# Four small moves in a MetaFormer block kernel: two token transposes, a split copy, four normalisations and one bias add

## The chip, the cores and the metric

The kernel runs on one core of a Trainium2 chip. The metric is the device time of one execution in microseconds (us), as the median of several runs; lower is better. Engines are named as the profile names them: PE is the matmul engine (TensorE), PEld its weight loads, DVE the VectorE, ACT the ScalarE, POOL the GpSimd, SP the SyncE that issues most transfers.

## The reference

The input x is 2 images of 128 channels by 1024 positions. Two blocks follow each other, both with a residual sum:

```
x = x + conv(ln_c(x))            # attention by optimal transport, per image
    q, k, v = 1x1 conv of ln_c(x);   negC = q k^T / sqrt(d)            (1024 x 1024)
    u    = logm - logsumexp(negC, rows)
    vpot = logm - logsumexp(negC + u, columns)
    out  = exp(negC + u + vpot) @ v
t = t + ffn(ln_t(t))             # per token, 2048 tokens, 8 experts
    gate = ln_t(t) @ Wg + bg;  the two largest logits are chosen, softmax over the two
    out  = sum over the two of w_e * (gelu(ln_t(t) @ W1[e] + b1[e]) @ W2[e] + b2[e])
```

## The kernel before, in words

All five engines run one hand-ordered program each; every wait is written out as a semaphore count. An engine takes its instructions in the written order, so an instruction that waits holds up all that stand behind it on its engine.

**Attention, once per image b (b = 0, 1), in 8 row tiles and then 8 column tiles of 128.** In the row stage PE makes a tile of logits (L457), DVE copies it to SBUF with its row minimum (`row_guard`, L885), ACT takes the exponentials and their sum (`row_exps`, L710). `row_log` (L722) takes the logarithm in two parts (row tiles 0 to 5, then 6 and 7), DVE turns it into the row log-sum (`row_logsumexp`, L894), PE spreads it over all partitions with 6 and then 2 transposes into the two halves of the PSUM tile `ps_o` (`spread_lse`, L489), and ACT copies these two halves to `lse_bc` (`copy_lse`, L727). In the column stage PE transposes the stored logits (`col_logits`, L479), DVE adds `lse_bc` and takes the column minimum (`col_logit`, L900), ACT takes exponentials, DVE scales a tile of v, and PE adds up the value product in `ps_o` (`plan_v`, L497). DVE then adds `ps_o` to x in two halves (L1124).

**Routing of image 0** is woven into the row stage of image 1: PE transposes x to tokens, DVE takes statistics and picks the experts, ACT writes the normalised tokens (`route_norm`, L741, eight instructions), POOL scatters them by expert to memory, and SP gathers them back in tiles of 128 tokens (L308).

**Experts, 46 steps p.** For each tile g of 128 tokens: PE transposes it (`tokens`, L543), ACT copies it to SBUF (`copy_tokens`, L796), PE makes the hidden layer from four matmuls (`hidden`, L622), ACT applies gelu (`gelu`, L802), PE makes the output from four matmuls (`outputs`, L635, which waits for gelu of its own tile and for the bias add of two tiles earlier, since two PSUM tiles take turns), DVE adds the bias (`add_bias`, L1127) and frees that PSUM tile, POOL scatters the result. Tiles 0 and 1 use PSUM banks that the column stage has left; the others use half of `ps_o`. In steps 0 to 6 the routing of image 1 is woven in: on PE `route_tokens`, `route_gate` and, in step 4, `route_rank` (L531); on DVE statistics, `route_pick` in four parts (L983), `route_slots` (L1012), each placed by `within(p, place)` (L1149), which DVE calls twice in a step, once ahead of and once behind the copy of an expert's weights (`first_weights`, L1052). `route_rank` waits for the picked experts; `hidden` of a step waits for the weight copy of that step.

**The end.** The last results are scattered, gathered back by token, weighted, summed and stored.

Of the kernel before, what the change touches and what calls it, by code (L numbers as in the profile page):

```python
# [18 lines left out]
def metaformer_block(  # L19
# [17 lines left out]
    B, C, N = x.shape  # L37
# [18 lines left out]
    with ExitStack() as ctx:  # L56
# [365 lines left out]
        def _(pe):  # L422
# [144 lines left out]
            for b in range(B):  # L567
                for i in range(NT):
                    if b >= 1 and i == NT - 1:
                        route_rank(b - 1)  # L570
                    row_logits(b, i)
                    if b >= 1 and i == 0:
                        route_tokens(b - 1)
                        route_gate(b - 1)
                if b + 1 < B:
                    norm_mean(2 * b + 2)
                if b == 0:
                    pe.wait_ge(consts_set, N_CONSTS)
                for i in range(2):
                    col_logits(b, i)  # L580
                for part in range(2):
                    spread_lse(b, part)
                if b + 1 < B:
                    norm_mean(2 * b + 3)
                    norm_var(2 * b + 2)
                else:
                    keep_warm(5, ps_a[:, 1, 2 * P:3 * P])
                for i in range(NT):
                    if i + 2 < NT:
                        col_logits(b, i + 2)  # L590
                    plan_v(b, i)
                    if b + 1 < B:

                        u = 2 * b + 2
                        if i == 0:
                            norm_var(u + 1)
                        if i == 3:
                            qk_product(u, 0)
                        if i == 4:
                            qk_product(u, 1)  # L600
                            v_product(u)
                        if i == 5:
                            qk_product(u + 1, 0)
                        if i == 6:
                            qk_product(u + 1, 1)
                            v_product(u + 1)
                    if b + 1 == B and i == NT - 1:
                        tokens(0)
                        tokens(1)

            def mix(b, q):

# [61 lines left out]
        def _(act):  # L674
# [92 lines left out]
            for b in range(B):  # L767
                for i in range(NT):
                    row_exps(b * NT + i)
                    if b >= 1 and i == 2:  # L770
                        for k in range(NT // 2, NT):
                            route_norm(b - 1, k)
                    if b >= 1 and i in (4, 5):
                        for k in range(2 * (i - 4), 2 * (i - 3)):
                            route_norm(b - 1, k)
                    if i == NT - 2:
                        row_log(b, 0)
                row_log(b, 1)
                for h in range(2):
                    copy_lse(b, h)  # L780
                if b + 1 < B:
                    norm_square(2 * b + 2)
                for i in range(NT):
                    col_exps(b * NT + i)
                    if b + 1 < B and i == 0:
                        norm_square(2 * b + 3)
                    if b + 1 < B:
                        u = 2 * b + 2
                        if i in (1, 2):
                            norm_seed(u + i - 1)  # L790
                        if i >= 4:
                            qk_copy(u + (i - 4) // 2, i % 2)
                    if b >= 1 and i == 4:
                        route_gate(b - 1)
# [44 lines left out]
        def _(dve):  # L839
# [54 lines left out]
            def row_logsumexp(b, part):  # L894

                r = slice(b * NT + LSE_PARTS[part].start, b * NT + LSE_PARTS[part].stop)
                dve.wait_ge(row_ln_done, 2 * b + part + 1)
                dve.tensor_tensor(row_lse[:, r], row_ln[:, r], row_min[:, r], ALU.subtract).then_inc(row_lse_done, 1)

            def col_logit(j):  # L900
                dve.wait_ge(col_mm, j + 1)
# [164 lines left out]
            for b in range(B):  # L1066
                for i in range(NT):
                    row_guard(b * NT + i)
                    if b >= 1:
                        if i == 0:  # L1070
                            route_stats(b - 1, 0)
                            route_stats(b - 1, 1)
                            route_moments(b - 1)
                            route_seed(b - 1)
                            route_gate(b - 1)
                        if i == 3:
                            for part in range(4):
                                route_pick(b - 1, part)
                        if i == 4:
                            route_slots(b - 1)  # L1080
                            copy_normed(b - 1, 0)
                row_logsumexp(b, 0)
                if b >= 1:
                    copy_normed(b - 1, 1)
                row_logsumexp(b, 1)
                if b + 1 < B:
                    centre(2 * b + 2)
                for i in range(NT):
                    col_logit(b * NT + i)
                    if b + 1 < B and i == 1:  # L1090
                        centre(2 * b + 3)
                    if i >= 1:
                        scale_v(b * NT + i - 1)
                    if b + 1 < B:
                        u = 2 * b + 2
                        if i in (3, 4):
                            norm(u + i - 3)
                        if i == 5:
                            qk_low(dve, u, 0)
                        if i == 6:  # L1100
                            qk_low(dve, u, 1)
                            add_v_bias(u)
                        if i == 7:
                            qk_low(dve, u + 1, 0)
                    if b >= 1 and i == 2:
                        for part in range(3):
                            route_map(b - 1, part)
                    if b >= 1 and i == 5:
                        route_weights(b - 1)
                scale_v(b * NT + NT - 1)  # L1110
                if b + 1 < B:
                    add_v_bias(2 * b + 3)
                    qk_low(dve, 2 * b + 3, 1)
                if b + 1 == B:
                    dve.wait_ge(w1_in, 16)
                    dve.wait_ge(b_in, 16 * 2)
                    dve.wait_ge(map_done, 1)
                    experts_of(mybir.EngineType.DVE, range(LOOK), expert)
                    for g in range(2):
                        first_weights(g)  # L1120
                dve.wait_ge(pv_mm, (b + 1) * NT)
                for h in (1, 0):

                    dve.tensor_tensor(x_sb[:, b, cols(h)], x_sb[:, b, cols(h)], ps_o[:, h, :], ALU.add)\  # L1124
                        .then_inc(t_done, 1)
# [23 lines left out]
            def within(p, place):  # L1149

                b = B - 1
                if (p, place) == (0, 1):
                    route_stats(b, 0)
                elif (p, place) == (1, 1):
                    route_stats(b, 1)
                    route_moments(b)
                    route_seed(b)
                    route_rstd()
                    route_gate(b)
                elif (p, place) == (2, 0):  # L1160
                    route_pick(b, 0)
                    route_pick(b, 1)
                elif (p, place) == (2, 1):
                    route_pick(b, 2)
                    route_pick(b, 3)
                elif (p, place) == (4, 1):
                    copy_normed(b, 0)
                elif (p, place) == (5, 0):
                    route_slots(b)
                elif (p, place) == (6, 0):  # L1170
                    copy_normed(b, 1)
                elif (p, place) == (6, 1):
                    for part in range(3):
                        route_map(b, part)
                elif place == 1 and MIX_FIRST <= p < MIX_FIRST + NT:
                    combine_first(p - MIX_FIRST)
                elif place == 0 and p - 1 in MIXES:
                    add_mixed(0, MIXES.index(p - 1))

            for p in range(STEPS):  # L1180
                if p >= 2:
                    add_bias(p - 2)
                within(p, 0)
                if p + 2 < G:
# [58 lines left out]
```

## Time and profile before

| | us |
|---|---|
| median of 3 runs | 223.83 |
| the 3 runs | 222.41, 223.83, 224.06 |
| the profiled execution, its own time | 224.94 |
| its span (first to last instruction) | 223.1 |

| engine | busy us | share of the span |
|---|---|---|
| PE | 196.6 | 88% |
| ACT | 133.8 | 60% |
| DVE | 127.1 | 57% |
| POOL | 86.2 | 39% |

The profiled execution is 1.1 us above the median of the runs, within the 1.65 us by which the three runs differ. The chain of waits, followed back from the last instruction, lies on PE for 73% of the span. The span falls into stages: convolution and its norms to 21 us, image 0 rows to 34, columns to 66, image 1 rows to 86, columns to 113, expert steps to 207, and the tail of transfers and sums to 223. Busy shares of whole engines say little here: what counts is which wait ends last at the place where an instruction is moved.

### The profile page before, as it was taken

To read this page: it belongs to the slowest core of one execution; us is meant where nothing else is said; L and a number is where in the kernel's file an instruction comes from. 1 tells how busy PE (TensorE), PEld (TensorE's weight loads), DVE (VectorE), ACT (ScalarE), POOL (GpSimd) and SP (SyncE) were. 2 spreads that over 40 slices of the span, in tenths; PEclk is the share of its full clock that TensorE was granted. 3 is DMA by queue.
4 is the path that set the end of the run, shared out by engine and by line. 5 is a ranking of instruction groups with operands and counts; after the bars stand their busy time and mean duration, and the time that the engine had idled before them with its cause. 6 is when DMAs were issued, how large, how long until landed. Compare 5 with 4: busy or idle time off the path is not lost.

```text
span 223.1 us, 4447 instructions
## 1 busy us (share of the span) xinstructions
PE 196.6 (88%) x1274; PEld 159.0 (71%) x1274; DVE 127.1 (57%) x401; ACT 133.8 (60%) x363; POOL 86.2 (39%) x167
## 2 busy tenths in 40 slices
PE   3997998899999976799999799999999999999222
PEld 0375875555557856555479799999999999999111
DVE  0275895698659895777468774333333333664224
ACT  2367497875552748644645587666666667766322
POOL 8200000000000407774000477777777777554400
PEclk9999999999999997899999999999999999999855
DMA  4999996000000001111660011115433461111262
GB/s 134 280 191 145 285 359 241 3 0 0 0 3 0 0 1 45 53 47 47 133 142 1 26 50 59 51 47 133 115 103 107 120 207 58 37 67 54 84 188 94
DMA packets 24743, 20.69 MB, mean 93 GB/s; under 512 B 3888, under 2 KB 20528, under 8 KB 24720
## 3 DMA queue, kind: packets, MB, share of 16 engines
q1 hardware_dynamic: 21648, 15.21, 27.9%
q0 software_dynamic: 2496, 5.13, 7.2%
q8 instruction: 11, 0.18, 0.3%
q10 hardware_dynamic: 576, 0.08, 0.3%
q14 instruction: 12, 0.10, 0.2%
HBM read 11.19 MB, written 9.21 MB: 91 GB/s over the span
## 4 chain that ended last, share of the span: by engine, by line
PE 73%; DVE 9%; issue 6%; DMA 5%; ACT 4%; SPq 1%; POOL 0%; POOLq 0%; DVEq 0%; ACTq 0%
PE ps_s L631 19%; PE ps_s L640 18%; PE ps_o L504 11%; PE ps_s L462 5%; PE ps_s L486 5%; DMA conv_wt_sb<-conv_wt 2%; PE ps_o L549 2%; DVE s_rows L891 2%; PE ps_a L432 2%; DMA lse_bc<-ys_scratch 2%; PE ps_o L462 2%; PE ps_a L444 2%; PE ps_o L554 1%; ACT qk_hi L704 1%; ACT qk L708 1%
## 5 line engine op out<-in xcount | busy, mean ns | idle before, releaser
L807 ACT ACTIVATE plan<-ps_s,w_now 128x128 f32<-128x128 f32 x184 | 52.6, 369 | 30.9 <-PE ps_s L631 30.8
L408 POOL DMA_INDIRECT ys_scratch<-s_rows,qk_hi x46 | 44.9, 976 | 40.8 <-DVE s_rows L1131 33.1
L640 PE MATMUL ps_s<-w_sb,plan 128*128 x368 | 49.0, 276 | 1.4 <-ACT plan L807 1.4
L631 PE MATMUL ps_s<-xt_sb,w_now 128*128 128x128 f32 x368 | 49.3, 277 | 0.5 <-ACT xt_sb L800 0.5
L640 PEld LDWEIGHTS ps_s<-w_sb,plan 128*128 128x128 f32 x368 | 44.7, 192 | 1.9 <-issue 1.8
L631 PEld LDWEIGHTS ps_s<-xt_sb,w_now 128*128 128x128 f32 x368 | 44.7, 192 | 0.9 <-issue 0.7
L1131 DVE TENSOR_TENSOR s_rows<-ps_s,b_sb 128x128 f32<-128x128 f32 x46 | 13.4, 292 | 45.0 <-PE ps_s L640 43.3
L402 POOL DMA_INDIRECT xs_scratch<-seeds,slot_of x32 | 31.6, 986 | 17.0 <-issue 7.9
L504 PE MATMUL ps_o<-plan,vs_sb 128*128 128x512 f32 x64 | 30.6, 601 | 2.2 <-ACT plan L738 1.9
L715 ACT ACTIVATE plan<-s_rows,row_min 128x1024 f32<-128x1024 f32 x16 | 18.4, 1152 | 15.4 <-DVE s_rows L891 14.7
L738 ACT ACTIVATE plan<-negz,col_min 128x1024 f32<-128x1024 f32 x16 | 18.3, 1146 | 11.8 <-PE ps_o L504 8.3
L907 DVE CUSTOM_DVE_ANT_0 negz<-ps_s,lse_bc 128x1024 f32<-128x1024 f32 x16 | 19.4, 1222 | 8.0 <-PE ps_s L486 5.3
L486 PEld LDWEIGHTS ps_s<-ident,s_rows 128*128 128x128 f32 x128 | 14.9, 143 | 10.5 <-issue 5.3
L486 PE MATMUL ps_s<-ident,s_rows 128*128 128x128 f32 x128 | 17.0, 278 | 3.8 <-DVE s_rows L891 3.2
L1057 DVE COPY w_now<-w_sb 128x516 f32 x46 | 19.8, 433 | 0.8 <-issue 0.8
L504 PEld LDWEIGHTS ps_o<-plan,vs_sb 128*128 128x128 f32 x64 | 10.9, 190 | 13.0 <-issue 9.8
L390 POOL IOTA seeds<- 128x8 int32 x2 | 0.2, 148 | 45.0 <-DVE xn L858 45.0
L891 DVE TENSOR_SCALAR_CACHE_REDUCE s_rows<-ps_s 128x1024 f32<-128x1024 f32 x12 | 14.6, 1224 | 1.5 <-PE ps_s L462 0.6
L800 ACT ACTIVATE xt_sb<-ps_o 128x128 f32<-128x128 f32 x44 | 13.0, 295 | 0.0
L549 PE MATMUL ps_o<-ident,qk_hi 128*128 128x128 f32 x44 | 12.0, 273 | 0.0
L428 PE MATMUL ps_a<-x_sb,mean_w 128*128 128x512 f32 x8 | 6.2, 863 | 3.6 <-DMA x_sb<-x 3.5
L462 PE MATMUL ps_s<-qk_hi 128*128 128x512 f32 x24 | 7.8, 407 | 1.4 <-DVE qk_lo L279 1.4
(151 smaller groups left out, 243.1 us busy)
## 6 DMA issues: line engine op xcount, KB each, us to landing
w_sb<-w SPq DMA_DIRECT2D x2, 2048.0 KB, 16.8
qk_hi<-xs_scratch SPq DMA_DIRECT2D x46, 64.5 KB, 2.1
xs_scratch<-negz SPq DMA_DIRECT2D x2, 774.0 KB, 12.5
xs_scratch<-lse_bc SPq DMA_DIRECT2D x2, 709.5 KB, 14.2
x_sb<-x SPq DMA_DIRECT2D x4, 256.0 KB, 4.8
negz<-ys_scratch SPq DMA_DIRECT2D x4, 256.0 KB, 4.1
lse_bc<-ys_scratch SPq DMA_DIRECT2D x4, 256.0 KB, 4.0
ys_scratch<-s_rows,qk_hi POOLq DMA_INDIRECT x46, 2.3
```

The source lines that it names most:

```text
L402: pool.indirect_dma_start((xs0_dram, xs1_dram)[b], bass.IndirectOffsetOnAxis(slot_of[:, b, k, i:i + 1], 0), xf_rows[:, k, i, :], None).the ...
L408: pool.indirect_dma_start((ys0_dram, ys1_dram)[g // TB], bass.IndirectOffsetOnAxis(xs_sb[:, g % ROWS, C:C + 1].bitcast(I32), 0), ys_sb[:, ...
L462: mm = pe.matmul(out[:, h, :], a[:, b, stat, tile(i)], c[:, b, mov, cols(h)], start=(part == 0), stop=(part == 2))
L486: mm = pe.transpose(ps_s[:, i % 2, k // (NT // 2), tile(k % (NT // 2))], s_rows[:, k, tile(i)], ident[:, :])
L504: mm = pe.matmul(ps_o[:, h, :], vs_sb[:, j % 2, :], plan[:, j % 2, cols(h)], start=(i == 0), stop=(i == NT - 1))
L631: mm = pe.matmul(ps_h[:, g % 2, tile(k)], w1_now[:, g % RING, tile(k)], xt_sb[:, g % 2, :], start=True, stop=True)
L640: mm = pe.matmul(ps_y[:, g % 2, :], act_g[:, g % 4, tile(k)], w2_sb[:, bass.ds(expert[g], 1), k, :].rearrange("p o c -> p (o c)"), start=( ...
L715: act.activation(plan[:, j % 2, :], s_rows[:, j % NT, :], ACT.Exp, bias=row_min[:, j:j + 1], scale=-1.0, accum_out=row_sum[:, j:j + 1])\
L807: ins = act.activation(act_g[:, g % 4, tile(k)], ps_h[:, g % 2, tile(k)], ACT.Gelu, bias=w1_now[:, g % RING, H + k:H + k + 1])
L891: dve.tensor_scalar(s_rows[:, j % NT, :], row_buf(j % NT).rearrange("p h n -> p (h n)"), 0.0, BIG, ALU.add, ALU.min, accum_out=row_min[:, ...
L907: dve.tensor_tensor_reduce(out=negz[:, j % 2, :], in0=ps_s[:, j % 2].rearrange("p h n -> p (h n)"), in1=lse_bc[:, j // NT, :], scale=1.0, ...
L1057: dve.tensor_copy(w1_now[:, g % RING, :], w1_sb[:, bass.ds(expert[g], 1), :].rearrange("p o h -> p (o h)"))\
```

## The change

Four places are edited, none of them in what is computed.

1. On PE the transposes of token tiles 0 and 1 stand ahead of the last value product of image 1, instead of behind it.
2. The second half of `lse_bc` is copied by DVE; ACT keeps the first. On DVE the copy stands behind `row_logsumexp` and, for image 0, behind the centring of the next half image.
3. The eight `route_norm` of image 0 on ACT stood as 4, 2 and 2 behind the row exponentials 2, 4 and 5 of image 1; now 4 and 4 behind 2 and 4.
4. On DVE `add_bias(1)` stood at the start of step 3; now it stands in step 2, behind the weight copy and ahead of parts 2 and 3 of `route_pick`.

```diff
@@ PE, column stage
                     if i + 2 < NT:
                         col_logits(b, i + 2)
+                    if b + 1 == B and i == NT - 1:
+                        tokens(0)
+                        tokens(1)
                     plan_v(b, i)
...
-                    if b + 1 == B and i == NT - 1:
-                        tokens(0)
-                        tokens(1)
@@ ACT, row stage
-                    if b >= 1 and i in (4, 5):
-                        for k in range(2 * (i - 4), 2 * (i - 3)):
+                    if b >= 1 and i == 4:
+                        for k in range(NT // 2):
                             route_norm(b - 1, k)
                     if i == NT - 2:
                         row_log(b, 0)
                 row_log(b, 1)
-                for h in range(2):
-                    copy_lse(b, h)
+                copy_lse(b, 0)
@@ DVE
+            def copy_lse(b, h):
+
+                dve.wait_ge(lse_mm, 2 * b + h + 1)
+                if b == 0:
+                    dve.wait_ge(pads_in, 16 * 4)
+                dve.tensor_copy(lse_bc[:, b, cols(h)], ps_o[:, h, :]).then_inc(lse_bc_done, 1)
...
                 row_logsumexp(b, 1)
                 if b + 1 < B:
                     centre(2 * b + 2)
+                copy_lse(b, 1)
                 for i in range(NT):
                     col_logit(b * NT + i)
@@ DVE, expert steps
                 elif (p, place) == (2, 1):
+                    add_bias(1)
                     route_pick(b, 2)
                     route_pick(b, 3)
...
             for p in range(STEPS):
-                if p >= 2:
+                if p >= 2 and p != 3:
                     add_bias(p - 2)
                 within(p, 0)
```

On PE, at the end of image 1's column stage (L486 column transposes, L504 the value product, L549 token transposes, L631 the hidden layer), the difference reads:

```order
 L486 MATMUL ps_s<-ident,s_rows 128x128 x8
-L504 MATMUL ps_o<-plan,vs_sb 128x512 x6
+L504 MATMUL ps_o<-plan,vs_sb 128x512 x4
 L549 MATMUL ps_s<-ident,qk_hi 128x128 x2
+L504 MATMUL ps_o<-plan,vs_sb 128x512 x2
 L269 TENSOR_LOAD tile_map
 L631 MATMUL ps_s<-xt_sb,w_now 128x128 x4
```

The two transposes now stand ahead of the last two of the value product's matmuls, and the hidden layer follows the product directly.

On DVE, in expert steps 2 and 3 (L1131 is `add_bias`, L1057 the weight copy, L993, L999, L932, L1008 and L1010 the picks), before:

```order
L993 MAX top<-gl 128x8 x8
L1057 ISA
L1057 COPY w_now<-w_sb 128x516
L999 MAX_INDEX top_at<-top,gl 128x8 x8
L932 TENSOR_TENSOR gl<-e_nos,top_at 128x128
L1008 TENSOR_TENSOR chosen<-gl 128x64
L1010 TENSOR_TENSOR gs<-top 128x8
L269 TENSOR_LOAD tile_map
L1131 ISA
L1131 TENSOR_TENSOR s_rows<-ps_s,b_sb 128x128
L1057 ISA
L1057 COPY w_now<-w_sb 128x516
```

and with the change (the same lines are six or seven numbers further down: L1138 is `add_bias`, L1063 the weight copy):

```order
L999 MAX top<-gl 128x8 x8
L1063 ISA
L1063 COPY w_now<-w_sb 128x516
L1138 ISA
L1138 TENSOR_TENSOR s_rows<-ps_s,b_sb 128x128
L1005 MAX_INDEX top_at<-top,gl 128x8 x8
L938 TENSOR_TENSOR gl<-e_nos,top_at 128x128
L1014 TENSOR_TENSOR chosen<-gl 128x64
L1016 TENSOR_TENSOR gs<-top 128x8
L269 TENSOR_LOAD tile_map
L1063 ISA
L1063 COPY w_now<-w_sb 128x516
```

The bias add of tile 1 has moved ahead of eleven instructions of the routing chain, which now come one add later.

On ACT, in the row stage of image 1 (L750 is `route_norm`, L715 the row exponentials, L725 the logarithms, L732 the copy of `lse_bc`), the difference reads:

```order
-L750 ACTIVATE seeds<-ps_a,rsq 128x128 x2
-L715 ACTIVATE plan,row_sum<-s_rows,row_min 128x1024
-L750 ACTIVATE seeds<-ps_a,rsq 128x128 x2
-L715 ACTIVATE plan,row_sum<-s_rows,row_min 128x1024
+L750 ACTIVATE seeds<-ps_a,rsq 128x128 x4
+L715 ACTIVATE plan,row_sum<-s_rows,row_min 128x1024 x2
 L725 ACTIVATE row_ln<-row_sum 128x6
 L715 ACTIVATE plan,row_sum<-s_rows,row_min 128x1024
 L725 ACTIVATE row_ln<-row_sum 128x2
-L732 ACTIVATE lse_bc<-ps_o 128x512 x2
+L732 ACTIVATE lse_bc<-ps_o 128x512
```

Two normalisations have gone from between two row exponentials to ahead of both, and one of the two copies has gone from ACT.

## Rows read from the trace of the kernel before

**Rows 1.** The page's chain of waits: share of the span by engine.

```profile
PE 73%; DVE 9%; issue 6%; DMA 5%; ACT 4%; SPq 1%; POOL 0%; POOLq 0%; DVEq 0%; ACTq 0%
```

**Rows 2.** Stretches: width, busy of PE, PEld, DVE, ACT, POOL, granted clock, DMA, GB/s.

```profile
88.00:90.00 2.00, 2.00 (x12) 2.00 (x11) 0.16 (x1) 1.24 (x5) 1.56 (x2) 0.50 0.12 35
...
150.00:206.00 56.00, 56.00 (x501) 55.81 (x500) 23.36 (x75) 37.88 (x145) 38.45 (x41) 1.00 0.35 100
```

**Rows 3.** Order of time, steps 2 to 5: start, duration, engine, line [idle before].

```profile
122.04 1.15 ACT L807 ACTIVATE plan<-ps_s,w_now 128x128 f32<-128x128 f32 x4
...
122.46 0.41 DVE L1057 COPY w_now<-w_sb 128x516 f32 x1
...
122.92 1.16 PE L631 MATMUL ps_s<-xt_sb,w_now 128*128 128x128 f32 x8
...
123.92 0.27 PE L549 MATMUL ps_o<-ident,qk_hi 128*128 128x128 f32 x1
...
124.33 0.23 DVE L1008 TENSOR_TENSOR chosen<-gl 128x64 fp32r<-128x64 f32 x1
...
124.81 0.29 DVE L1131 TENSOR_TENSOR s_rows<-ps_s,b_sb 128x128 f32<-128x128 f32 x1 [0.17 <-issue]
...
125.34 1.15 PE L640 MATMUL ps_s<-w_sb,plan 128*128 x8 [1.15 <-ACT plan L807]
...
127.37 1.14 PE L631 MATMUL ps_s<-xt_sb,w_now 128*128 128x128 f32 x8
```

**Rows 4.** Line 640 near 125 us: PE's sequencer; ns min/median/max, first to last.

```profile
L640 PEldq FUSED_REGOPS  x4: 46/46/46, 125.2 to 125.6; - x4
```

**Rows 5.** Order of time, from the last value product into step 0.

```profile
108.80 3.86 PE L504 MATMUL ps_o<-plan,vs_sb 128*128 128x512 f32 x8
...
110.67 0.30 PEld L504 LDWEIGHTS ps_o<-plan,vs_sb 128*128 128x128 f32 x2 [0.75 <-ACT plan L738]
...
112.70 1.28 DVE L1124 TENSOR_TENSOR x_sb<-x_sb,ps_o 128x512 f32<-128x512 f32 x2 [0.80 <-PE ps_o L504]
112.81 0.45 ACT L800 ACTIVATE xt_sb<-ps_s 128x128 f32<-128x128 f32 x2 [1.46 <-PE ps_s L549]
...
113.39 1.13 PE L631 MATMUL ps_s<-xt_sb,w_now 128*128 128x128 f32 x8 [0.52 <-ACT xt_sb L800]
...
114.47 1.04 PE L520 MATMUL ps_a<-ident,x_sb 128*128 128x128 f32 x8
```

**Rows 6.** Line 308, the gathers of image 0: issue times in ns, and landing.

```profile
L308 SPq DMA_DIRECT2D qk_hi<-xs_scratch x23: 339/432/442, 105.2 to 115.5; - x23
...
DMA to landing us min/median/max: 1.8/2.1/2.4
```

**Rows 7.** Order of time, image 0, from the spread to the first column tile.

```profile
35.53 1.04 PE L493 MATMUL ps_o<-ident,row_lse 128*128 128x128 f32 x8
...
35.99 0.69 DVE L844 TENSOR_TENSOR cen<-x_sb,ps_a 128x512 f32<-128x512 f32 x1
...
36.39 1.08 ACT L732 ACTIVATE lse_bc<-ps_o 128x512 f32<-128x512 f32 x2 [0.52 <-PE ps_o L493]
...
37.61 1.23 DVE L907 CUSTOM_DVE_ANT_0 negz<-ps_s,lse_bc 128x1024 f32<-128x1024 f32 x1 [0.94 <-ACT lse_bc L732]
```

**Rows 8.** DVE groups by line and form: busy us, mean ns of one.

```profile
L844 DVE TENSOR_TENSOR cen<-x_sb,ps_a 128x512 f32<-128x512 f32 x4 | 2.7, 684 | 0.4 <-PE ps_a L428 0.4
...
L1064 DVE COPY seeds<-seeds 128x512 f32<-128x512 f32 x4 | 1.7, 422 | 0.5 <-ACT seeds L750 0.5
```

**Rows 9.** Line 493 in image 1: ns min/median/max, first and last start.

```profile
L493 PE MATMUL ps_o<-ident,row_lse x8: 421/421/421, 87.8 to 89.3; 128*128 128x128 f32 x8
```

**Rows 10.** Order of time, image 1, from the row stage to the columns.

```profile
84.07 1.15 ACT L715 ACTIVATE plan<-s_rows,row_min 128x1024 f32<-128x1024 f32 x1 [1.58 <-DVE s_rows L891]
...
88.63 0.16 DVE L898 TENSOR_TENSOR row_lse<-row_ln,row_min 128x2 f32<-128x2 f32 x1 [0.86 <-ACT row_ln L725]
...
90.55 1.23 DVE L907 CUSTOM_DVE_ANT_0 negz<-ps_s,lse_bc 128x1024 f32<-128x1024 f32 x1 [1.75 <-ACT lse_bc L732]
```

## The prediction, made before the changed kernel was run

> **What bounds the kernel now.** I read the chain of waits first: 73% of it is PE [rows 1], so an edit pays where it lets PE go on sooner. The table of stretches says how far such a gain carries: from 150 to 206 us PE is busy without a gap (56.00 of 56.00) while DVE, ACT and POOL are not full [rows 2], and the tail behind follows PE's last tile. What is saved ahead of 150 us therefore reaches the end, if nothing else becomes late. Then I read the order of time at the four edited places. The reader is to see there one real stall of PE in the expert steps [rows 3], one short stop between the stages [rows 5], and two waits of DVE for `lse_bc` [rows 7, 10].
>
> **The change part by part**
>
> *The bias add (edit 4).* In step 4 PE ends its share of `hidden` and the token transpose started at 123.92; `outputs(3)` could follow 0.11 us behind it, at 124.03 (transposes of this kind run at such a pitch: eight start within 1.04 less the last one's 0.27 us [rows 7]). It starts at 125.34 [rows 3]. The view puts this wait down to ACT's gelu. The code says otherwise: `outputs(3)` waits for the gelu of tile 3, which is the group at 122.04 and ends at 123.19, and for `add_bias(1)`, which DVE runs from 124.81 to 125.10 [rows 3]. Four address computations of PE's sequencer, 46 ns each, begin at 125.2 [rows 4], right behind that add; the first product follows. So the stall of 125.34 - 124.03 = 1.31 us belongs to `add_bias(1)`, which stood behind the whole routing pick.
>
> Moved ahead of parts 2 and 3, the add runs behind the weight copy at 122.46 to 122.87, so from about 122.95 to 123.24; with the 0.24 us that PE needed after it before (125.34 - 125.10), `outputs(3)` is free at 123.48, ahead of 124.03. The whole 1.31 us goes. What is late next: `route_rank` needs `chosen`, which ended at 124.56 [rows 3] and now comes one add later, 0.29 and some 0.07 for its address: 124.92, plus 0.04 to PE, 124.96. `outputs(3)` takes PE from 124.03 to about 124.92, so `route_rank` waits some 0.05 us. The weight copy for step 5, behind the pick, ends near 125.6, and `hidden(5)` comes at 127.37 - 1.25 = 126.12. `route_slots` and the scatters behind it on POOL come 0.5 us earlier or more, none later. **Saved: 1.31 - 0.06 = 1.25 us.**
>
> *The transposes (edit 1).* Before, the value product runs to 112.66, the two transposes come behind it, ACT copies them at 112.81 to 113.26 and `hidden(0)` starts at 113.39 [rows 5]. Now the transposes run while PE would have waited for the last scaled v: the last product's weights are loaded at 110.67 after a wait [rows 5], and the eight product matmuls, 3.86 us less a tail, have a pitch near 0.43, so the earlier product leaves PE at about 110.52. Two transposes of 0.11 end at 110.74; the product starts where it did, at 110.78, or up to 0.05 later. ACT's table load and copies lie beside the product, and `hidden(0)` follows it at about 112.5. But that isn't the gain. `route_tokens` waits for both halves of DVE's add to x, 112.70 + 1.28 = 113.98 [rows 5], which starts at the product's end as before. PE, which reached it at 114.47, now stands there idle until about 114.05. **Saved: 0.4 us**, between 0 (if the transposes push the product by as much) and 0.5. The gather that the transposes need is issued from 105.2 on and lands 1.8 to 2.4 us later [rows 6], so tile 1 is there by about 108.0, 2.5 us early. The rest of the chain, token transpose, statistics on DVE, gate, shifts as a whole.
>
> *The split copy (edit 2).* It stands once in each image. Image 0: ACT's two copies take 36.39 to 37.47, and DVE starts the column sum at 37.61 [rows 7]. Now DVE copies behind its centring, which ends at 36.68. The copy's price is not in the trace: a copy of 128x512 within SBUF takes 422 ns, an operation of that size with its source in PSUM 684 ns [rows 8]; these are the ends. I take 684, since the row that reads PSUM is the nearer one. That gives 36.72 + 0.68 = 37.40, the column sum at 37.45, **0.16 us saved** (0.42 by the cheap end). ACT's norm starts 0.4 us earlier, which only removes a later candidate.
>
> Image 1: the last of the eight spread transposes starts at 89.3 and takes 0.42 [rows 9], so DVE copies from 89.77 to 90.45 and the column sum starts at 90.50 instead of 90.55 [rows 10]: **0.05 us saved** (0.3 by the cheap end). It is this little because PE's granted clock is 0.50 there, the lower of its levels, 1.2 GHz [rows 2], so that the spread itself ends late.
>
> The Trainium skill ("VectorE: DVE Perf Modes", "Why PSUM operands drop a tier") lets a 32-bit copy that reads PSUM run at one element per cycle only, half of what it grants within SBUF; by that rule the two copies save the 0.21 us above, by the cheap row they would save 0.72. No row here shows a PSUM copy of this size.
>
> *The normalisations (edit 3).* ACT has 1.58 us of wait ahead of the exponential at 84.07 [rows 10], and two normalisations more fit there. The two row exponentials behind then lose 0.7 us of ACT work, and the last row log-sum, at 88.63 [rows 10], comes at about 87.9. Nobody profits: the spread's second part stands on PE behind the first, which ends near 89.3 at the low clock. **Saved: 0.**
>
> *The sum.* 1.25 + 0.40 + 0.16 + 0.05 + 0 = 1.86 us against the profiled execution's own 224.94, that is 223.1, its span 221.2. That execution lay 1.1 us above the median of the runs; the gain is a difference inside it, so I take it off the median: 223.83 - 1.86 = **222.0 us**, 0.8% less.
>
> **The rivals**
>
> *N, the stall is the gelu's.* If the view of waits is right and `outputs(3)` waits for the gelu that starts near 124.1, edit 4 gives nothing and 0.6 us are left: 223.2. For it speaks the name in the row; against it the written count and the sequencer's time [rows 3, 4]. Chance 0.14.
>
> *H, the stall moves on.* If the pick, one add later and itself waiting for `outputs(1)`, holds `route_rank` or the weight copy of step 5, half of edit 4 is lost again: 222.6. Against it: `outputs(1)` ends some 1.7 us ahead of the add's new place. Chance 0.12.
>
> *F, the clock stays up in image 1's spread.* The stretch at 0.50 [rows 2] is no property of the code alone. If PE keeps the upper level, 2.4 GHz, there, the eight spread transposes take 0.11 each as in image 0 [rows 7], and edit 3 counts: the log-sum at 87.9 lets the spread end near 88.4, DVE's copy at 89.15, the column sum at 89.25 instead of 90.55. That is 1.3 us in place of 0.05, so 220.8. Against it: what empties PE ahead of this stretch, DVE's row copies, is as before. The Trainium skill ("TensorE: Matmul & The Clock Gate", "HAM oscillation") says that idle gaps between bursts of matmuls send the array back to its half clock; this trace agrees, 0.50 in 88 to 90 us behind PE's wait. By that rule the clock falls again, F does not come about, and the time stays at 222.0. Chance 0.13.
>
> *S, slower: the low clock reaches the value product.* The place is the first product of image 1, near 93.8 us. Before, the low stretch ended short of it. At half the clock a product takes 3.4 instead of 1.72 us, and two of them cost 3.4 us: 222.0 + 3.4 = 225.4, 0.7% slower than before. It decides from the point at which the low stretch outlasts the first column sum by a microsecond or more; a third product would be needed to pass 1%. For it: the copies and normalisations move the times of this stage against each other. Against: the busy work of PE there is the same in amount and order. Chance 0.08.
>
> **How the numbers follow.** The forecast has 0.53, with a range of its own from 221.4 to 222.6: copies at their cheap end, the transposes between 0 and 0.5, and the scatter of the runs, whose three times differ by 1.65 us. With H (222.6), N (223.2) and part of F (220.8) the range for 8 in 10 is **220.9 to 223.4**; left out are S, half of F and the tails.
>
> A median of this kernel can tell about 1%, here 2.2 us, from no change. Under 221.59 lie F (0.13) and some two fifths of the forecast (0.21): faster 0.34, put at 0.35. Over 226.07 lies a part of S, that with a third product (222.0 + 5.1): 0.05. Within 1%: 0.60.
>
> **What would show it.** In the profile of the changed kernel: `add_bias(1)` ahead of the index search, and no gap of PE ahead of `outputs(3)` in step 4; N is right if a gap of about 1 us stays with the add long done, H if the gap stands ahead of `route_rank` or `hidden(5)`. `hidden(0)` directly behind the product and a new short wait of PE ahead of `route_tokens`. DVE's copy at 0.42 or 0.68 us, the column sums 0.16 and 0.05 us earlier relative to their spreads. A granted clock at or above 0.9 in the spread of image 1 would be F, one of 0.5 in the value product S. The prediction is wrong if POOL's last scatter stops following PE, or if PE shows gaps between 130 and 206 us.

## The result, and the profile after

The changed kernel takes **221.21 us** (median of 4 runs, 220.0 to 221.81), beside 223.5 for the kernel before in the same session (222.41 to 224.06). The ratio is 0.9876, with an interval of [0.9835, 0.9916]: 1.2% faster (the two medians by themselves lie 1.0% apart). I had said 222.0, with 0.8% as the likeliest and "within 1%" at 0.60. The time lies inside the range of 220.9 to 223.4, but the gain is larger than forecast, and the text below looks for the part that I missed. The profiled execution took 221.81 us, its span is 220.0, its mean granted clock 0.970 (before: 224.94, 223.1 and 0.963).

PE still carries the end, as in [rows 1]; from the page's chain of waits, shares by engine:

```profile
PE 73%; DVE 10%; issue 6%; DMA 5%; ACT 3%; SPq 1%; POOL 0%; POOLq 0%; DVEq 0%; ACTq 0%
```

**Image 0, the split copy.** Order of time of the changed kernel (start, duration, engine, line, operation, [idle before]), to be read against [rows 7]:

```profile
36.48 0.60 ACT L732 ACTIVATE lse_bc<-ps_o 128x512 f32<-128x512 f32 x1 [0.52 <-PE ps_o L493]
...
36.69 0.69 DVE L904 COPY lse_bc<-ps_o 128x512 f32<-128x512 f32 x1
...
37.52 1.23 DVE L913 CUSTOM_DVE_ANT_0 negz<-ps_s,lse_bc 128x1024 f32<-128x1024 f32 x1
```

DVE's copy takes 0.69 us, and the column sum no longer waits: no bracket stands behind its row.

**Image 1, the same place.** First the stretches of the changed kernel (width, busy of PE, PEld, DVE, ACT, POOL, granted clock, DMA, GB/s), then its order of time:

```profile
87.00:88.00 1.00, 1.00 (x11) 0.91 (x9) 0.14 (x2) 0.81 (x3) 0.69 (x2) 1.00 0.24 70
88.00:89.00 1.00, 1.00 (x10) 0.91 (x9) 0.47 (x2) 0.60 (x1) 0.69 (x2) 1.00 0.02 4
```

```profile
85.01 1.22 DVE L890 TENSOR_SCALAR_CACHE_REDUCE s_rows<-ps_s 128x1024 f32<-128x1024 f32 x1
...
85.16 0.98 PE L486 MATMUL ps_s<-ident,s_rows 128*128 128x128 f32 x7 [3.01 <-DVE s_rows L890]
...
87.33 1.19 PE L493 MATMUL ps_o<-ident,row_lse 128*128 128x128 f32 x8
...
87.88 0.16 DVE L897 TENSOR_TENSOR row_lse<-row_ln,row_min 128x2 f32<-128x2 f32 x1 [0.86 <-ACT row_ln L725]
...
88.56 0.69 DVE L904 COPY lse_bc<-ps_o 128x512 f32<-128x512 f32 x1 [0.53 <-PE ps_o L493]
...
89.38 1.23 DVE L913 CUSTOM_DVE_ANT_0 negz<-ps_s,lse_bc 128x1024 f32<-128x1024 f32 x1
```

Here is what I had not forecast. The granted clock is 1.00 (2.4 GHz) in the stretch where it was 0.50 before [rows 2], the eight spread transposes take 1.19 us in all, where they took 1.9 us from 87.8 to 89.7 [rows 9], and the last row log-sum (87.88) is used by PE as soon as it is there. From the last row copy on DVE (85.01) to the first column sum (89.38) it is 4.37 us. In the kernel before, the same row is

```profile
85.10 1.22 DVE L891 TENSOR_SCALAR_CACHE_REDUCE s_rows<-ps_s 128x1024 f32<-128x1024 f32 x1
```

and the column sum came at 90.55 [rows 10], 5.45 us behind it.

**The last value product and step 0**, order of time, against [rows 5]:

```profile
109.32 0.38 PE L549 MATMUL ps_s<-ident,qk_hi 128*128 128x128 f32 x2
...
109.54 1.88 PE L504 MATMUL ps_o<-plan,vs_sb 128*128 128x512 f32 x4
...
111.26 1.05 PE L631 MATMUL ps_s<-xt_sb,w_now 128*128 128x128 f32 x8
...
111.46 1.28 DVE L1131 TENSOR_TENSOR x_sb<-x_sb,ps_o 128x512 f32<-128x512 f32 x2 [0.83 <-PE ps_o L504]
...
112.80 1.09 PE L520 MATMUL ps_a<-ident,x_sb 128*128 128x128 f32 x8 [0.27 <-DVE x_sb L1131]
...
113.93 0.89 DVE L948 BATCH_NORM_STATS2 stats<-ps_a 128x6 f32<-128x128 f32 x4 [0.85 <-PE ps_a L520]
```

`hidden(0)` (L631) follows the product directly, and PE then stands 0.27 us ahead of `route_tokens` (L520), waiting for DVE's add to x.

**Steps 3 to 5**, order of time, against [rows 3]:

```profile
121.16 0.28 DVE L1138 TENSOR_TENSOR s_rows<-ps_s,b_sb 128x128 f32<-128x128 f32 x1
...
122.30 0.27 PE L549 MATMUL ps_o<-ident,qk_hi 128*128 128x128 f32 x1
...
122.41 1.06 PE L640 MATMUL ps_s<-w_sb,plan 128*128 x8
...
122.91 0.23 DVE L1014 TENSOR_TENSOR chosen<-gl 128x64 fp32r<-128x64 f32 x1
...
123.22 0.28 PE L535 MATMUL ps_a<-chosen,ones_r 128*128 128x64 f32 x1
...
124.34 1.14 PE L631 MATMUL ps_s<-xt_sb,w_now 128*128 128x128 f32 x8
```

`add_bias(1)` runs at 121.16, `outputs(3)` (L640) starts 0.11 us behind the token transpose (L549), and neither it nor `route_rank` (L535) nor `hidden(5)` (124.34) waits.

**Where the 3.1 us of the two profiles lie.** I cut both executions at the same events: the first row copy of image 0 on DVE, the last row copies, the first column sums, the last column sum, the first statistics of step 0 (L948 above) and `hidden(5)`. Each figure is a difference of two starts.

| stretch | before | after | gain |
|---|---|---|---|
| start to first row copy | 23.59 | 23.68 | -0.09 |
| image 0: last row copy to first column sum | 4.48 | 4.30 | 0.18 |
| image 1: the same | 5.45 | 4.37 | 1.08 |
| image 1: first to last column sum | 16.47 | 16.37 | 0.10 |
| last column sum to first statistics | 8.52 | 8.18 | 0.34 |
| first statistics to `hidden(5)` | 11.83 | 10.41 | 1.42 |
| `hidden(5)` to the end | 95.73 | 95.66 | 0.07 |

The stretches left out are equal in both within 0.01 us. The last row answers one premise: what is gained ahead reaches the end, and nothing is given back. The surprise is the third row: 1.08 us where I had 0.05.

### The profile page after: what moved, and what is told of

The parts are those of the page before. It is cut to its first block, busy times and chain, and to the rows that moved or that the text cites. A ratio compares the mean times of both kernels' runs of the same rounds, so it can differ in the third digit from the quotient of the medians.

```text
span 220.0 us, 4447 instructions
## 1 busy us (share of the span) xinstructions
PE 195.0 (89%) x1274; PEld 157.4 (72%) x1274; DVE 128.5 (58%) x403; ACT 132.8 (60%) x361; POOL 85.2 (39%) x167
## 4 chain that ended last, share of the span: by engine, by line
PE 73%; DVE 10%; issue 6%; DMA 5%; ACT 3%; SPq 1%; POOL 0%; POOLq 0%; DVEq 0%; ACTq 0%
PE ps_s L631 19%; PE ps_s L640 18%; PE ps_o L504 12%; PE ps_s L462 5%; PE ps_s L486 5%; DMA conv_wt_sb<-conv_wt 2%; PE ps_o L549 2%; DMA lse_bc<-ys_scratch 2%; PE ps_a L432 2%; DVE s_rows L890 2%; PE ps_o L462 2%; PE ps_a L444 2%; PE ps_o L554 1%; ACT qk_hi L704 1%; ACT qk L708 1%
## 5 line engine op out<-in xcount | busy, mean ns | idle before, releaser
L631 PE MATMUL ps_s<-xt_sb,w_now 128*128 128x128 f32 x368 | 49.2, 277 | 0.0
L640 PE MATMUL ps_s<-w_sb,plan 128*128 x368 | 48.9, 276 | 0.2 <-ACT plan L806 0.2
L631 PEld LDWEIGHTS ps_s<-xt_sb,w_now 128*128 128x128 f32 x368 | 44.8, 192 | 0.6 <-DVE w_now L1063 0.2
L640 PEld LDWEIGHTS ps_s<-w_sb,plan 128*128 128x128 f32 x368 | 44.7, 192 | 0.6 <-issue 0.4
L1138 DVE TENSOR_TENSOR s_rows<-ps_s,b_sb 128x128 f32<-128x128 f32 x46 | 13.4, 291 | 44.2 <-PE ps_s L640 43.8
L402 POOL DMA_INDIRECT xs_scratch<-seeds,slot_of x32 | 30.9, 967 | 17.0 <-issue 9.5
L504 PE MATMUL ps_o<-plan,vs_sb 128*128 128x512 f32 x64 | 30.6, 600 | 2.2 <-ACT plan L738 1.8
L715 ACT ACTIVATE plan<-s_rows,row_min 128x1024 f32<-128x1024 f32 x16 | 18.4, 1152 | 14.7 <-DVE s_rows L890 14.0
L486 PEld LDWEIGHTS ps_s<-ident,s_rows 128*128 128x128 f32 x128 | 14.6, 141 | 11.2 <-issue 5.3
L1063 DVE COPY w_now<-w_sb 128x516 f32 x46 | 20.2, 440 | 1.1 <-issue 1.1
L486 PE MATMUL ps_s<-ident,s_rows 128*128 128x128 f32 x128 | 16.6, 274 | 4.2 <-DVE s_rows L890 3.2
L504 PEld LDWEIGHTS ps_o<-plan,vs_sb 128*128 128x128 f32 x64 | 10.9, 190 | 12.2 <-issue 9.8
L549 PE MATMUL ps_o<-ident,qk_hi 128*128 128x128 f32 x44 | 12.1, 274 | 0.0
L279 DVE TENSOR_TENSOR qk_lo<-qk,qk_hi 128x512 fp32r<-128x512 f32 x8 | 5.5, 691 | 6.1 <-ACT qk L708 6.1
```

The source lines that it names most:

```text
L402: pool.indirect_dma_start((xs0_dram, xs1_dram)[b], bass.IndirectOffsetOnAxis(slot_of[:, b, k, i:i + 1], 0), xf_rows[:, k, i, :], None).the ...
L486: mm = pe.transpose(ps_s[:, i % 2, k // (NT // 2), tile(k % (NT // 2))], s_rows[:, k, tile(i)], ident[:, :])
L504: mm = pe.matmul(ps_o[:, h, :], vs_sb[:, j % 2, :], plan[:, j % 2, cols(h)], start=(i == 0), stop=(i == NT - 1))
L631: mm = pe.matmul(ps_h[:, g % 2, tile(k)], w1_now[:, g % RING, tile(k)], xt_sb[:, g % 2, :], start=True, stop=True)
L640: mm = pe.matmul(ps_y[:, g % 2, :], act_g[:, g % 4, tile(k)], w2_sb[:, bass.ds(expert[g], 1), k, :].rearrange("p o c -> p (o c)"), start=( ...
L715: act.activation(plan[:, j % 2, :], s_rows[:, j % NT, :], ACT.Exp, bias=row_min[:, j:j + 1], scale=-1.0, accum_out=row_sum[:, j:j + 1])\
```

## The experiments

The question was what made image 1's spread 1.08 us shorter. One theory: the edits themselves keep PE's clock up there, so that the whole 1.08 us belongs to them. Its rival: the clock's level there varies from one execution to the next of the same code, and edit 3 is worth something of its own whenever the level is the upper one. In what follows "the spread" is image 1's stretch from last row copy to first column sum.

### One edit at a time

`x_before` is the unchanged kernel. The three others are the kernel before with edit 4 alone, with edit 1 alone, and with edits 2 and 3 (the hunks are shortened here):

```diff
x_e4:   elif (p, place) == (2, 1):
+           add_bias(1)
x_e1:   +  if b + 1 == B and i == NT - 1: tokens(0); tokens(1)   # ahead of plan_v
x_e23:  -  for h in range(2): copy_lse(b, h)
        +  copy_lse(b, 0)                  # and DVE's copy_lse(b, 1)
        -  if b >= 1 and i in (4, 5): ...
        +  if b >= 1 and i == 4: ...       # four normalisations
```

> The kernel before once more, unchanged, to see its executions one by one. Two theories on the missing microsecond (the column sum of image 1 came 1.17 us earlier in the changed kernel's profile, 0.14 was forecast up to there). Theory C, the clock: the stretch at the lower granted clock, 1.2 GHz, in image 1's spread comes and goes between executions whatever the code; then some executions of this kernel show a mean granted clock near 0.970 and others near 0.963, and those at 0.970 are about 0.6 us shorter. Theory E, the edits: the code of before always falls low there and the changed code never does; then all executions here lie near 0.963.

> Edit 4 alone (add_bias(1) moved into step 2). Both theories: PE's gap ahead of outputs(3) goes, hidden(5) comes 1.25 to 1.35 us earlier, ratio 0.994. Rival N (the stall is the gelu's): the gap stays, ratio 1.000. Rival H (the stall moves on): 0.6 us, ratio 0.997.

> Edit 1 alone (the two token transposes ahead of the last value product). Both theories: hidden(0) follows the product directly, but route_tokens still waits for DVE's second half of the add to x, so 0.4 us and a ratio of 0.998. If route_tokens did not wait, 0.9 us.

> Edits 2 and 3 alone (split copy, normalisations moved). Theory C: 0.2 us where the clock falls low in both kernels, about 0.8 us (0.16 in image 0, 0.65 in image 1) where it stays at the upper level in both, so a ratio between 0.996 and 0.999, and the executions here show both mean clocks. Theory E: 1.2 us, a ratio of 0.9945, and a mean clock near 0.970 in every execution.

| kernel | ratio to before | spread | lowest clock there | column sum to statistics | statistics to `hidden(5)` |
|---|---|---|---|---|---|
| `x_before` | 1.0020 [0.9986, 1.0053] | 6.34 | 0.50 | 8.52 | 11.82 |
| `x_e4` | 0.9943 [0.9915, 0.9972] | 5.43 | 0.50 | 8.52 | 10.41 |
| `x_e1` | 1.0004 [0.9979, 1.0029] | 4.95 | 1.00 | 8.18 | 11.87 |
| `x_e23` | 0.9967 [0.9936, 0.9998] | 4.36 | 1.00 | 8.52 | 11.82 |

Edit 4 gives its whole 1.41 us alone, and edit 1 its 0.34. The timing sees edit 4 (0.57% of 224 is 1.28 us) and, just, edits 2 and 3; it can't see edit 1, whose 0.15% lies inside its interval.

The spread says more, and the times alone would not have chosen between the theories: the interval of `x_e23` holds the 0.9945 of the first theory as well as the 0.996 to 0.999 of its rival. `x_before`, `x_e4` and `x_e1` run the same instructions up to the end of this stretch, and so does the profile of before, and they took 6.34, 5.43, 4.95 and 5.45 us. Stretches of `x_before` (columns as above):

```profile
86.00:87.00 1.00, 1.00 (x7) 1.00 (x6) 0.16 (x1) 0.96 (x3) 0.99 (x1) 0.50 0.24 70
...
128.00:130.00 2.00, 2.00 (x12) 2.00 (x11) 0.92 (x3) 1.70 (x7) 1.63 (x2) 0.50 0.19 55
```

In this execution the clock was at the lower level (1.2 GHz) from 83 to 89 us, and a second time from 127 to 130, in the steps behind the stall that edit 4 removes. Order of time of `x_e1`, whose clock was 1.00 through the whole spread:

```profile
85.23 1.22 DVE L891 TENSOR_SCALAR_CACHE_REDUCE s_rows<-ps_s 128x1024 f32<-128x1024 f32 x1
...
88.98 0.43 PE L493 MATMUL ps_o<-ident,row_lse 128*128 128x128 f32 x2 [0.49 <-DVE row_lse L898]
...
90.18 1.22 DVE L907 CUSTOM_DVE_ANT_0 negz<-ps_s,lse_bc 128x1024 f32<-128x1024 f32 x1 [1.25 <-ACT lse_bc L732]
```

With the old order of ACT and the upper clock, PE waits 0.49 us for the last row log-sum ahead of the second part of the spread. So ACT's row exponentials bound this place then, and edit 3, which takes two normalisations out from between them, has something to win.

### The changed kernel again

`x_after` and `y_after` (in a later batch) are the changed kernel, without an edit.

> The changed kernel once more, unchanged. Theory C (the clock falls low or not in image 1's spread by the execution, whatever the code): the sum of the edits at one clock is 0.18 + 0.58 + 0.34 + 1.42 = 2.5 us, ratio 0.989; its profile may show the low stretch too. Theory E (edits 2 and 3 keep the clock up): the clock stays up here each time, and the ratio is 0.986 or less.

> The changed kernel beside the version with idle products and split token transposes, on one chip. Ratio to before 0.988 to 0.990 (2.5 us at one clock, somewhat more or less by the executions in which the clock falls low).

Times: 222.04 us, 0.9899 [0.9864, 0.9934], and 221.86, 0.9881 [0.9851, 0.9911]. `y_after` has the spread at 4.37 us and the upper clock. `x_after` has 5.60; its order of time and one stretch:

```profile
84.26 3.33 PE L486 MATMUL ps_s<-ident,s_rows 128*128 128x128 f32 x16 [3.01 <-DVE s_rows L890]
...
89.72 1.22 DVE L913 CUSTOM_DVE_ANT_0 negz<-ps_s,lse_bc 128x1024 f32<-128x1024 f32 x1
```

```profile
86.00:87.00 1.00, 1.00 (x7) 1.00 (x6) 0.14 (x2) 0.92 (x3) 0.69 (x2) 0.50 0.20 62
```

So the changed kernel falls to 1.2 GHz too, in one of three profiles, and the first theory falls. PE stands idle for 3.0 us ahead of L486 in all eight profiles of these kernels; behind it the clock was low in four (before, `x_before`, `x_e4`, `x_after`) and up in four (after, `y_after`, `x_e1`, `x_e23`). In the one profile of the changed kernel at the low level the change gains nothing in this place: 5.60 stands beside 5.45, 5.43 and 6.34.

### The same level for both: 11 products in the gap

To compare at one clock, 11 more products whose result nobody reads (the kernel before has such fillers in other places, L554) fill most of PE's idle time ahead of L486; what they wait for, `route_slots` of image 0, ends inside that gap. `x_before_warm` and `x_after_warm` have this, and `x_after_warm_no3` is the changed kernel with it and with edit 3 undone:

```diff
     if b == 0:
         pe.wait_ge(consts_set, N_CONSTS)
+    else:
+        pe.wait_ge(slots_done, b)
+        keep_warm(11, ps_a[:, 1, 2 * P:3 * P])
```

> The kernel before with eleven idle products on PE behind the rank products of image 1's row stage, in a PSUM range that nobody reads, so that PE does not stand idle for 3 us there. Theory C: the granted clock stays at the upper level from there to the spread; last row copy to first column sum takes 4.95 us, against 5.43 to 6.34 where the clock was low; ratio to before about 0.997. Theory E: the clock falls all the same, ratio 1.000.

> The changed kernel with the same eleven idle products. Theory C: the clock is up, last row copy to first column sum takes 4.36 us, and the ratio to the kernel before with these products is 0.989 (2.5 us). Theory E: the edits have no worth of their own in image 1 once the clock is held up, so 1.95 us between the two, ratio 0.9913.

> The changed kernel with the eleven idle products and without edit 3 (normalisations back to 4, 2 and 2). Theory C: at the upper clock the log-sum's arrival bounds the spread, so edit 3 is worth most of the 0.58 us of image 1: last row copy to first column sum about 4.95 less what the split copy saves, 4.7 to 4.95. If the split copy alone did it, 4.4.

The clock was 1.00 through the spread in all three. The spread took 4.95, 4.36 and 5.05 us; the times were 222.9 (0.9938 [0.9908, 0.9968]), 220.95 (0.9827 [0.9779, 0.9875]) and 221.01 (0.9848 [0.9802, 0.9895]). The rows of the first two, `x_before_warm` and then `x_after_warm`:

```profile
84.29 1.22 DVE L894 TENSOR_SCALAR_CACHE_REDUCE s_rows<-ps_s 128x1024 f32<-128x1024 f32 x1
...
89.24 1.23 DVE L910 CUSTOM_DVE_ANT_0 negz<-ps_s,lse_bc 128x1024 f32<-128x1024 f32 x1 [1.25 <-ACT lse_bc L735]
```

```profile
84.80 1.22 DVE L893 TENSOR_SCALAR_CACHE_REDUCE s_rows<-ps_s 128x1024 f32<-128x1024 f32 x1
...
89.16 1.23 DVE L916 CUSTOM_DVE_ANT_0 negz<-ps_s,lse_bc 128x1024 f32<-128x1024 f32 x1
```

Order of time of `x_after_warm_no3`:

```profile
83.46 1.22 DVE L893 TENSOR_SCALAR_CACHE_REDUCE s_rows<-ps_s 128x1024 f32<-128x1024 f32 x1
...
87.22 0.43 PE L493 MATMUL ps_o<-ident,row_lse 128*128 128x128 f32 x2 [0.49 <-DVE row_lse L900]
...
87.69 0.69 DVE L907 COPY lse_bc<-ps_o 128x512 f32<-128x512 f32 x1 [0.53 <-PE ps_o L493]
...
88.51 1.23 DVE L916 CUSTOM_DVE_ANT_0 negz<-ps_s,lse_bc 128x1024 f32<-128x1024 f32 x1
```

The wait of 0.49 us is back without edit 3, and the stretch is 0.69 us longer than with it. The split copy alone is here 0.10 us worse than two copies on ACT (5.05 against 4.95), since DVE's copy takes 0.69 us and ACT's first half was done early. The products alone made the kernel before 0.6% faster, twice what I had expected (0.997, just outside the interval). The times leave the theories open here too: between the two kernels with products the ratios differ by 0.0111, or 2.5 us, as the rival has it, but the medians by 1.95 us, as the first theory has it. And 220.95 and 221.01 don't separate 0.69 us of 221. It is the rows that decide.

One thing the products did not mend. Order of time of `x_before_warm` behind the stall of `outputs(3)`:

```profile
126.14 2.05 PE L634 MATMUL ps_s<-xt_sb,w_now 128*128 128x128 f32 x8
```

`hidden(5)` takes 2.05 us and not 1.14, with a granted clock of 0.50 from 126 to 129 us. Behind the stall that edit 4 removes the clock was low in two profiles (this one and `x_before`) of the six that have the stall. In none of the eight without it was the clock low there; two of six against none of eight is too little to show that the edit prevents it.

### Edit 3 alone, and a version with the next wait cut

`x_before_warm_e3` adds edit 3 alone to `x_before_warm`. `x_after_warm_split` takes `x_after_warm` and cuts the wait that edit 1 left: `route_tokens` transposes the half of x that is added first, and waits for the other half only then. `y_after_warm_split` is the same kernel in the batch of `y_after`.

```diff
-    pe.wait_ge(t_done, 2 * (b + 1))
+    pe.wait_ge(t_done, 2 * b + 1)
-    for i in range(NT):
+    for i in (*range(NT // 2, NT), *range(NT // 2)):
+        if i == 0:
+            pe.wait_ge(t_done, 2 * (b + 1))
```

> The kernel before with the eleven idle products and edit 3 alone. If edit 3 carries the gain of image 1 at the upper clock by itself (theory C as mended: the last log-sum bounds the spread there), last row copy to first column sum takes 4.3 to 4.5 us as in the changed kernel with idle products (4.36), the split copy adding nothing in image 1; image 0 keeps 4.48. If the split copy is needed too, 4.7 or more.

> The changed kernel with the eleven idle products, and the token transposes of the last routing step in two halves: tiles 4 to 7 when DVE's first half of the add to x is done, tiles 0 to 3 after the second. If PE's short wait ahead of these transposes (0.27 us in the changed kernel) is what edit 1 left, the first expert statistics come 0.2 to 0.3 us earlier after the last column sum (8.18 before, 7.9 now), and the ratio to before is 0.981 to 0.983; if the second half of the add bounds them, nothing changes.

> The changed kernel with the eleven idle products and the token transposes in two halves, beside the changed kernel on one chip. 0.43 us from the halves, seen in the profile, and about 0.5 us on average from the clock that no longer falls low: ratio to before 0.984 to 0.986, 0.004 under the changed kernel's. If the clock's fall is rare here, 0.002.

Order of time of `x_before_warm_e3`:

```profile
85.18 1.22 DVE L894 TENSOR_SCALAR_CACHE_REDUCE s_rows<-ps_s 128x1024 f32<-128x1024 f32 x1
...
86.68 0.17 DVE L901 TENSOR_TENSOR row_lse<-row_ln,row_min 128x6 f32<-128x6 f32 x1 [0.27 <-ACT row_ln L728]
...
87.51 1.19 PE L493 MATMUL ps_o<-ident,row_lse 128*128 128x128 f32 x8
...
89.58 1.23 DVE L910 CUSTOM_DVE_ANT_0 negz<-ps_s,lse_bc 128x1024 f32<-128x1024 f32 x1 [1.37 <-ACT lse_bc L735]
```

The spread runs as one group again and the stretch takes 4.40 us, against 4.95 without edit 3 and 4.36 with edits 2 and 3. Edit 3 alone is worth 0.55 us, and the split copy adds 0.04. The time of this kernel did not show it: 223.69 us, 0.9986 [0.9949, 1.0024], where `x_before_warm` had 222.9. That is a miss of the timing, and one reason for it can be seen. The opening of the program, up to the first row copy, took 22.0 to 23.7 us over the fourteen profiles, whatever the edit, and 23.66 in this kernel's profile against 22.81 in that of `x_before_warm`. Most of the difference comes from four products of the second norm, here in `x_before`, in `x_after` and in `after`, the changed kernel's first profile:

```profile
8.05 2.22 PE L432 MATMUL ps_a<-sq,mean_w 128*128 128x512 f32 x4 [0.42 <-ACT sq L686]
```

```profile
8.02 2.84 PE L432 MATMUL ps_a<-sq,mean_w 128*128 128x512 f32 x4 [0.36 <-ACT sq L686]
```

```profile
8.19 3.78 PE L432 MATMUL ps_a<-sq,mean_w 128*128 128x512 f32 x4 [0.52 <-ACT sq L686]
```

The granted clock tells these three apart. The trace's first record of it, a level of 1.00, stands at 7.5, 9.8 and 12.1 us; ahead of that there is no record, and the view of stretches prints 1.00 for want of one. In the six profiles with the first record at 6.9 to 7.5 us the four products take 1.98 to 2.22 us, in the six with it at 11.9 to 12.4 us they take 3.78. In the two with it at 9.7 and 9.8 us the first product takes 1.22 us and the last two, which lie behind the record, 0.59 each. So these products ran at the lower level until the clock rose. The timed executions have no rows, so that the opening explains those two medians is argued, not shown.

The last kernel, order of time:

```profile
110.91 1.09 PE L522 MATMUL ps_a<-ident,x_sb 128*128 128x128 f32 x8
...
112.04 0.89 DVE L953 BATCH_NORM_STATS2 stats<-ps_a 128x6 f32<-128x128 f32 x4 [0.41 <-PE ps_a L522]
```

No wait stands ahead of `route_tokens` now, and the statistics come 7.75 us behind the last column sum, 0.43 less than in the changed kernel. I had expected 0.2 to 0.3. In time this did not show at first: `x_after_warm_split` took 220.95 us, 0.9884 [0.9841, 0.9927], where I had expected 0.981 to 0.983. `y_after_warm_split` took 219.95, 0.9823 [0.9773, 0.9872], beside 221.86 for the changed kernel in the same batch. It has the lowest median of all kernels here, but its interval overlaps that of the changed kernel.

## Why the prediction was right or wrong

**The bias add (edit 4): right.** Predicted 1.25 us, measured 1.41 (`x_e4`) and 1.42. The stall belonged to `add_bias(1)`, as the written wait and the sequencer's time said, and not to the gelu that the view of waits names: rival N falls. The 0.06 us set aside for `route_rank` was not needed, so rival H falls too; and `outputs(3)`, which no longer starts out of a wait, takes 1.06 and not 1.15 us.

**The transposes (edit 1): right.** Predicted 0.40, measured 0.34 to the statistics. `hidden(0)` follows the product, and the new short wait ahead of `route_tokens` is there, 0.27 us.

**The split copy (edit 2): right in image 0.** Image 0: predicted 0.16, measured 0.18. Of the two ends for the copy I had taken 0.684 us, and it takes 0.69. By the rule of the Trainium skill ("VectorE: DVE Perf Modes", "Why PSUM operands drop a tier") a 32-bit copy that reads PSUM gets half the rate of one within SBUF; the rows agree that it is slower, 0.69 beside 0.42 us, 1.6 times as long. Image 1: the 0.05 was worked out for the low level, and the one profile at that level shows no gain (5.60). At the upper level the split copy is worth 0.04 with edit 3 and -0.10 without it; that 0.04 lies near the 0.05 is chance.

**The normalisations (edit 3): wrong, and this is the step that failed.** I had priced it at 0, because "the spread's second part stands on PE behind the first, which ends near 89.3 at the low clock". Where the clock is low the one profile agrees: the changed kernel took 5.60 us in `x_after`, no less than before. But I read the one profiled execution's 0.50 as this kernel's state. At the upper level edit 3 is worth 0.55 us alone and 0.69 beside the split copy. With its measured price the sum at the upper level is 1.42 + 0.34 + 0.18 + 0.58 (edits 2 and 3 in image 1, 4.95 - 4.37) = 2.52 us, and 223.83 - 2.52 = 221.3; measured was 221.21. So close an agreement is luck: the three runs behind 223.83 differ by 1.65 us, and the kernel before's 223.5 of the same session would give 221.0.

**Rival F** named this mechanism, at a chance of 0.13 and 220.8 us. In the profile pair it came about: 1.08 us, against 1.3 priced. But only 0.58 of it is the change; the other 0.50 is the clock that happened to be low in before's profile (5.45 - 4.95). My argument against F was that what empties PE ahead of the stretch is as before. That is so, 3.01 us of idle time in both, and it decided nothing. The rule that I had set beside it, that idle gaps between bursts send the array back to its half clock (the Trainium skill, "TensorE: Matmul & The Clock Gate", "HAM oscillation"), was followed by the low level in four of the eight profiles and not in the other four.

**The edits do not settle the clock.** The mean granted clock of each execution points the same way (the last 10 to 13 us, the tail, are at the lower level in all fourteen profiles). `x_e1` and `x_e23`, with the stall and no low stretch ahead of the tail, have 0.974; the profile of before, with one, has 0.963, and `x_before`, with two, 0.952. Of 96 executions of the kernel before, 32 had 0.972 or more. The changed kernel's profiles without a low stretch have 0.970 and 0.971, the one with it 0.964, and 8 of its 20 executions reached 0.970. A third and two fifths: by this count, executions without a low stretch ahead of the tail are about as common without the edits as with them. Where it lay in the executions without a trace isn't known. All four executions of the first result had 0.970 or 0.971, and only four of the 16 later ones: that the first result fell wholly on the upper level was luck too. With the 11 products, 19 of 24 executions of the changed kernel and its two variants have 0.970 or more, two have 0.969, and three, the slowest of the split version, 0.964 or 0.965: a low stretch looks rarer there, but is not ruled out.

The changed kernel's executions without a low stretch have a median of 221.4 us (8), those at 0.964 one of 222.0 (7). In the kernel before I had expected the same 0.6 us, and missed: 224.2 at 0.972 and more (32), 223.8 from 0.962 to 0.968 (43). The opening, which differs by 1.7 us between executions, is larger than that; that it hides the difference is argued, not shown.

**Rival S** did not come about: no product of image 1 ran at the low clock in the changed kernel's profile, and the low stretch of `x_after` ended at 88 us. The low clock did reach another place that I had not named, the expert steps behind edit 4's stall.

**The chances.** "Within 1%" had 0.60, and the ratio's 1.2% lies beyond it, though its interval reaches down to 0.8%. With edit 3 at its price for the upper level, the likeliest case would have stood at 221.3, past the 1% bound of 221.59.

## What to carry to other kernels

A granted clock below 1.00 in one profiled execution is one draw: price an edit at both levels, and look at whether the stretch in question ran at the upper level in another stage of the same kernel (image 0 did). Where the view names one engine for a stall, hold the name against every wait that the code writes out: here another of them ended last. When executions differ by more than the edit, cut the traces at the same events and compare stretch by stretch.

## What the runs showed of the hardware that I had not expected

The same instructions behind the same idle time on PE, 3.00 to 3.03 us, ran at 1.2 GHz in four profiles and at 2.4 GHz in four; the low stretch lay at 83 to 89 us, 85 to 88, 85 to 89 and 87 to 90 us, and in the old order of the kernel it cost the spread 0.48 to 1.39 us (5.43 and 6.34 against 4.95). In all six profiles with 11 idle products in that gap the clock stayed up there.

The opening's four products took 1.98 to 3.78 us, by how late the clock rose: its first record lay between 6.9 and 12.4 us, whatever the edit. What sets that moment stays open.
